# The last four batches of a two-layer decoder in two interleaved halves

### What does this kernel compute?

```python
# retention: queries from x, keys and values from the context
qh = _xpos(q @ Wq); kh = _xpos(k @ Wk, inverse_scale=True); vh = v @ Wv
scores = jnp.einsum('bld,bmd->blm', qh, kh) * mask[None, :, :]
return scores @ vh
...
# feed-forward: xq = round(x * 127 / max|x|) by row, weights ternary
gate = silu(_bitlinear(x, w_gate)); up = _bitlinear(x, w_up)
return _bitlinear(gate * up, w_down)
```

### Which lines change?

- Keys and values of group 4 are made and rotated in a tick of their own (`kv`, tick 58), among group 3's first steps.
- Group 4 is cut into two parts of two batches. Its first part's norm, transposes and queries are put into ticks around the attention of batch 7; all that is left stands in one written list, `TAIL`, in the order in which each engine takes its share of it.
- Norms of group 4: variance plus epsilon on VectorE, one power on GpSimd, the subtraction and multiplication on VectorE; the norm at the end is done by single batches.
- The feed-forward part of batch 3 and the last norm of group 3 are moved into `TAIL`. A first Silu on a spare column stands early in ScalarE's share.
- Some buffers and accumulator banks move (`lA`, `lC`, `lD`, `lE`, `kx1`, `vx1`, `x5r`, the gate and down banks).

```diff
-        LBANKS = {3: (5, 6, 7), 4: (4, 0, 1)}
+        LBANKS = (5, 6, 7)
         def gate_bank(b):
-            return 6 if b < B0[-1] else 2 * (b % 2)
-        def gates_at(g, j):
-            ahead = int(g == LATES[-1])
-            return [B0[g] + k for k in (range(ahead + 1) if j == 0 else (j + ahead,)) if k < N[g]]
+            return 0 if b in (5, 7) else 6
         def down_bank(b):
-            return LBANKS[LATES[b >= B0[-1]]][0]
+            return 4 if b >= B0[-1] else 5
+        def late_of(b):
+            return LATES[b >= B0[-1]]
+        def half(x, h):
+            return x[:, h * TP:(h + 1) * TP]
+        def pair(h):
+            return slice(B0[-1] + 2 * h, B0[-1] + 2 * h + 2)
...
-        SLACK = {"mid": {}, "late": {2: 1, 9: 1, 10: 3, 12: 2, 14: 2, 16: 2, 18: 2, 21: 14}}
+        SLACK = {"mid": {}, "late": {2: 1, 9: 1, 10: 3, 12: 2, 14: 2, 16: 2}}
         at = plan("mid", 0, 4 * LAST[0] + 6, 1, (0, 2))
         at = plan("mid", 1, *max((at[0] + 1, 0), (4 * LAST[1] + 7, 0)), (0, 1, 2))
         at = plan("mid", 2, *max((at[0] + 1, 0), (4 * LAST[2] + 7, 0)), (1,))
-        at = plan("late", 3, *max(at, (T1 + u1(LAST[3]) + 13, 0)), (0, 1))
-        at = max(at, plan("late", 4, T1 + u1(LAST[4]) + 11, 0, (0, 1), FFN_END[3]))
-        TICKS1 = at[0] + 1 - T1
+        at = max(at, (T1 + u1(LAST[3]) + 13, 0))
+        TICKS.setdefault((at[0] + 1, 0), []).append(("tail", "kv", 0))
+        plan("late", 3, *at, (0, 1))
+        END = T1 + u1(NB - 1) + 10
+        for t, k, what, n in ((END - 3, 0, "ln", 0), (END - 2, 1, "norm", 0), (END - 1, 2, "turn", 0), (END, 2, "q", 0)):
+            TICKS.setdefault((t, k), []).append(("tail", what, n))
+        TAIL = (("ln", 1), ("rot", 0), ("scores", 0), ("norm", 1), ("turn", 1), ("whole", 2), ("decay", 0), ("sum", 0),
+                ("product", 3), ("q", 1), ("down", 2), ("round", 3), ("add", 0), ("rot", 1), ("scores", 1), ("norm", 2),
+                ("decay", 1), ("sum", 1), ("plus", 2), ("quant", 0), ("x5T", 0), ("gates", 4), ("silu", 4), ("add", 1),
+                ("whole", 3), ("down", 3), ("gates", 5), ("silu", 5), ("norm", 3), ("quant", 1), ("x5T", 1),
+                ("product", 4), ("round", 4), ("plus", 3), ("ln3", 0), ("gates", 6), ("silu", 6), ("product", 5), ("round", 5),
+                ("whole", 4), ("down", 4), ("end3", 0), ("product", 6), ("gates", 7), ("silu", 7), ("end3", 1),
+                ("round", 6), ("plus", 4), ("whole", 5), ("down", 5), ("end3", 2), ("product", 7), ("round", 7), ("end", 4),
+                ("plus", 5), ("whole", 6), ("down", 6), ("end3", 3), ("end", 5), ("plus", 6), ("whole", 7), ("down", 7), ("end", 6),
+                ("plus", 7), ("end", 7))
+        TICKS[END + 1, 0] = [("tail", *x) for x in TAIL]
+        TICKS1 = END + 2 - T1
...
-                if i == 13 + 2 * N[g]:
-                    rsqrt(g, 2)
+            def root(n, b):
+                pool.wait_ge(s("variance"), n)
+                tt(rstd[:, b], nwt[:, 0, b], mhalf[:, b], ALU.pow).then_inc(s("root"), 1)
+            def tail(what, n):
+                if what == "ln":
+                    root(n + 1, pair(n))
+                if what == "add":
+                    root(n + 3, pair(n))
+                if what == "ln3":
+                    rsqrt(3, 2)
+                if what == "plus" and n >= B0[-1]:
+                    root(n + 1, slice(n, n + 1))
...
+            def tail(what, n):
+                g = LATES[-1]
+                if what == "kv":
+                    pe.wait_ge(s("k1_mul"), 1)
+                    pe.wait_ge(s("vx1"), 1)
+                    mm(bank(LBANKS[1]), wx1[:, 2, :], tokens(cT, g), start=True, stop=True)
+                    mm(bank(LBANKS[2]), wx1[:, 3, :], tokens(cT, g), start=True, stop=True).then_inc(s("pe_k1"), 1)
+                    tiles(g, bank(LBANKS[0]), tokens(cT, g), wx1[:, 4, :], True).then_inc(s("pe_vx1"), 1)
+                if what == "turn":
+                    if n == 0:
+                        for w in range(3):
+                            pe.wait_ge(s1_free[w], (len(q_use) + len(k_use) + 2 - w) // 3)
+                    pe.wait_ge(s("x_norm"), n + 1)
+                    for b in range(2):
+                        m = turn(bank(2 + n)[:, b * P:(b + 1) * P], xt[:, B0[g] + 2 * n + b, :], ident[:])
+                    m.then_inc(s("pe_x4"), 1)
+                if what == "q":
+                    pe.wait_ge(s("x4T"), n + 1)
+                    for w in range(2):
+                        m = mm(half(bank(n), w), wx1[:, w, :], half(tokens(xT, g), n), start=True, stop=True)
+                    m.then_inc(s("pe_q4"), 1)
+                if what == "scores":
+                    pe.wait_ge(s("k1_rot"), 2)
+                    pe.wait_ge(s("q4_rot"), n + 1)
+                    for b in range(2 * n, 2 * n + 2):
+                        c = slice(b * P, (b + 1) * P)
+                        m = mm(bank(2 + n)[:, (b % 2) * P:(b % 2 + 1) * P], kx1[g][:, c], lA[g][:, c], start=True, stop=True)
+                    m.then_inc(s("pe_s4"), 1)
+                if what == "sum":
+                    pe.wait_ge(s("s4"), n + 1)
+                    for b in range(2 * n, 2 * n + 2):
+                        c = slice(b * P, (b + 1) * P)
+                        m = mm(bank(n)[:, (b % 2) * P:(b % 2 + 1) * P], lD[g][:, c], vx1[g][:, c], start=True, stop=True)
+                    m.then_inc(s("pe_o4"), 1)
+                if what == "x5T":
+                    pe.wait_ge(s("x5q4"), n + 1)
+                    for b in range(2):
+                        m = turn(bank(2 + n).bitcast(BF16)[:, b * P:(b + 1) * P],
+                                 half(x5q[g], n)[:, b * P:(b + 1) * P], ident_b[:])
+                    m.then_inc(s("pe_x5T4"), 1)
+                if what == "gates":
+                    pe.wait_ge(s("x5T4"), 1 if n < 6 else 2)
+                    if n == 5:
+                        pe.wait_ge(s("o4"), 2)
+                    gates(n)
+                if what == "down":
+                    down(n)
...
+            def tail(what, n):
+                g = LATES[-1]
+                if what == "kv":
+                    act.wait_ge(s("pe_vx1"), 2)
+                    fn(vx1[g], bank(LBANKS[0]), ACT.Copy).then_inc(s("vx1"), 1)
+                if what == "ln" and n == 1:
+                    fn(sm8[:, 7, 0:1], mhalf[:, 0:1], ACT.Silu)
+                if what == "turn":
+                    act.wait_ge(s("pe_x4"), n + 1)
+                    fn(half(tokens(xT, g), n), half(bank(2 + n), 0), ACT.Copy).then_inc(s("x4T"), 1)
+                if what == "x5T":
+                    act.wait_ge(s("pe_x5T4"), n + 1)
+                    fn(half(x5T[g], n), half(bank(2 + n).bitcast(BF16), 0), ACT.Copy).then_inc(s("x5T4"), 1)
+                if what == "silu":
+                    act.wait_ge(s("gu_scale"), 2 + n // 6)
+                    silu(n, ACT.Silu)
+                if what == "round":
+                    whole(n)
+                if what == "down":
+                    copy_hidden(n)
+                if what == "end3":
+                    act.wait_ge(s("rstd3"), 3)
+                    fn(xt[:, n, :], res[:, n, :], ACT.Identity, bias=shift[:, n:n + 1], scale=rstd[:, n:n + 1])\
+                        .then_inc(s("xn3"), 1)
...
-                if g == LATES[-1]:
-                    dve.wait_ge(s("rstd4"), k + 1)
-                    for b in range(B0[g] + 2, B0[g] + 4):
-                        ts(xt[:, b, :], res[:, b, :], mv[:, b, 0:1], rstd[:, b:b + 1], ALU.subtract, ALU.mult)\
-                            .then_inc(s("xn4_dve"), 1)
+            def variance(bs):
+                for b in range(bs.start, bs.stop):
+                    m = V_.bn_stats(stats[:, b, :], res[:, b, :])
+                link(m)
+                for b in range(bs.start, bs.stop):
+                    m = V_.bn_aggr(mv[:, b, :], stats[:, b, :])
+                link(m)
+                ts(nwt[:, 0, bs], mv[:, bs, 1], EPS, None, ALU.add).then_inc(s("variance"), 1)
+            def centre(n, bs):
+                dve.wait_ge(s("root"), n)
+                for b in range(bs.start, bs.stop):
+                    m = ts(xt[:, b, :], res[:, b, :], mv[:, b, 0:1], rstd[:, b:b + 1], ALU.subtract, ALU.mult)
+                return m
...
+            def quantise(g, j0, n, last):
+                hb4 = slice(B0[g] + j0, B0[g] + j0 + n)
+                link(V_.tensor_reduce(sm8[:, 0, hb4], xt[:, hb4], AX_X, ALU.max, apply_absolute_value=True))
+                link(ts(sm8[:, 1, hb4], sm8[:, 0, hb4], 1e-5, 1.0 / 127.0, ALU.max, ALU.mult))
+                link(V_.reciprocal(sm8[:, 2, hb4], sm8[:, 1, hb4]))
+                for j in range(j0, j0 + n):
+                    b = B0[g] + j
+                    m = ts(x5r[g][:, j * P:(j + 1) * P], xt[:, b, :], sm8[:, 2, b:b + 1], MAGIC,
+                           ALU.mult, ALU.add)
+                link(m)
+                cols = slice(j0 * P, (j0 + n) * P)
```

(183 more changed lines are left out.)

63 lines of the change are left out of this document (16 added, 47 removed).

### Where does the old version spend its time?

The page is one execution under the profiler, slowest core; times in us unless marked ns, Lnnn a source line. Parts: engine busy times, 40 slices in busy tenths (PEclk is TensorE's granted clock), DMA queues, the critical chain, the costliest instruction groups (busy, mean ns, idle before and its releaser), DMA issues.

```text
span 329.7 us, 6843 instructions
## 1 busy us (share of the span) xinstructions
PE 253.7 (77%) x2658; PEld 191.9 (58%) x2658; DVE 209.2 (63%) x534; ACT 147.6 (45%) x275; POOL 72.1 (22%) x107
## 2 busy tenths in 40 slices
PE   3578679989998999798967999999887767652430
PEld 3546667978787988686844666666564434240110
DVE  2855996499657995765544666567475756354662
ACT  5962663376339545425322444453344543202651
POOL 5793000000011001443017473252020002021002
PEclk9967999999999999999978999999999896555555
DMA  7994631543142503444000800013000000000011
GB/s 233 393 258 141 139 67 66 137 104 82 67 129 64 129 34 118 103 115 51 2 1 2 155 2 2 2 40 66 3 0 2 1 2 0 0 0 1 0 32 32
DMA packets 27823, 22.86 MB, mean 69 GB/s; under 512 B 19152, under 2 KB 24400, under 8 KB 27088
## 3 DMA queue, kind: packets, MB, share of 16 engines
q1 hardware_dynamic: 27792, 22.43, 25.9%
HBM read 12.20 MB, written 6.03 MB: 55 GB/s over the span
## 4 chain that ended last, share of the span: by engine, by line
PE 47%; DVE 26%; ACT 13%; issue 8%; POOL 3%; DMA 1%; SPq 1%; ACTq 0%; DVEq 0%; POOLq 0%
DVE arena L1096 6%; ACT arena L899 4%; PE PS L516 4%; PE PS L619 3%; PE PS L696 3%; ACT xt L922 3%; PE PS L592 3%; PE PS L718 2%; PE PS L560 2%; PE PS L611 2%; PE PS L702 2%; PE PS L701 2%; PE PS L561 2%; POOL rstd L443 2%; DVE stats L1155 2%
## 5 line engine op out<-in xcount | busy, mean ns | idle before, releaser
L441 POOL TENSOR_SCALAR shift<-mv 128x3 f32<-128x3 f32 (+2 forms) x15 | 3.6, 241 | 233.3 <-DVE mv L1158 233.3
L1096 DVE TENSOR_TENSOR arena<-PS,arena 64x512 f16<-64x512 f32 x64 | 44.1, 690 | 9.2 <-ACT arena L899 8.0
L899 ACT ACTIVATE arena<-PS 64x512 f16<-64x512 f32 x64 | 37.8, 591 | 25.4 <-PE PS L547 24.9
L978 ACT ACTIVATE PT<-PS 128x512 f32<-128x512 f32 x32 | 19.1, 596 | 35.1 <-PE PS L702 34.9
L922 ACT ACTIVATE xt<-res,shift,rstd 128x128 f32<-128x128 f32 x42 | 17.7, 483 | 32.6 <-POOL shift L444 32.5
L1231 DVE TENSOR_REDUCE rowmax<-PS 128x4 f32<-128x512 f32 x32 | 21.9, 686 | 13.1 <-PE PS L704 12.6
L545 PE MATMUL PS<-xh,w0l 128*128 128x256 f32 x64 | 21.0, 329 | 11.8 <-DVE arena L1096 6.2
L912 ACT ACTIVATE PT<-PS 128x512 f32<-128x512 f32 x32 | 19.1, 598 | 15.8 <-PE PS L576 14.5
L1101 DVE TENSOR_REDUCE rowmax<-PS 128x4 f32<-128x512 f32 x32 | 21.7, 682 | 6.5 <-PE PS L561 6.4
L592 PE MATMUL PS<-V,PT 128*64 128x68 f32 x512 | 22.2, 229 | 1.9 <-DVE On L1125 1.9
L574 PE MATMUL PS<-arena 128*128 128x128 f16 x128 | 23.3, 221 | 0.1
(11 more groups left out here) (209 smaller groups left out, 657.0 us busy)
## 6 DMA issues: line engine op xcount, KB each, us to landing
arena<-arena SPq DMA_DIRECT2D x8, 512.0 KB, 4.9
v_piece<-VN SPq DMA_DIRECT2D x8, 512.0 KB, 2.9
V<-v_piece SPq DMA_DIRECT2D x64, 64.0 KB, 2.5
arena<-k_piece SPq DMA_DIRECT2D x4, 192.0 KB, 4.3
arena<-q_piece SPq DMA_DIRECT2D x4, 192.0 KB, 6.4
q_piece<-VN SPq DMA_DIRECT2D x6, 96.0 KB, 1.7
w<-wk SPq DMA_DIRECT2D x2, 256.0 KB, 3.4
w<-wq SPq DMA_DIRECT2D x2, 256.0 KB, 4.5
```

The lines of the kernel that those rows point to most:

```text
L899: m = fn(dst[:, a], src[a * 64:(a + 1) * 64], ACT.Copy)
L1096: m = tt(lower[:, a], src[a * 64:(a + 1) * 64], upper[:, a], ALU.subtract)
```

### How long did it take before?

| | before |
|---|---|
| time, median of 3 runs | 331.38 us (329.28 to 332.88) |
| the profiled execution, and its span | 331.54 us, 329.7 us |
| busy share: PE, DVE, ACT, POOL | 77%, 63%, 45%, 22% |
| chain that ended last: PE, DVE, ACT, issue, POOL | 47%, 26%, 13%, 8%, 3% |

### Did it help?

Run time went down by 4.1%.

| | before | after |
|---|---|---|
| median | 331.39 us (329.28 to 332.88, 4 runs) | 317.06 us (315.59 to 319.23, 4 runs) |
| ratio | | 0.959, 95% interval 0.954 to 0.964 |
| profiled execution, span | 331.54, 329.7 us | 315.59, 312.9 us |
| tail: last attention output to last normalising operation, starts | 271.48 to 325.82: 54.3 us | 272.93 to 310.58: 37.7 us |

What follows compares the result with a forecast made beforehand. The prediction took the serial tail after the last attention output as the bound, no engine being its limit. Tail 54.3 to 41 us, attention 2.5 us later: 331.4 + 2.5 - 13.3 = 320.6 us; predicted 320.5, range 314 to 327.5 us.

Steps and rivals of the forecast that it cites:

- three ways in which the change shortens the tail: Tail: group 4's norm stops waiting behind batch 3's hidden product, keys and values leave, two halves run offset; no separate sizes.
- The offset: Tail: two halves of two batches run offset, one's TensorE steps and GpSimd roots covering the other's VectorE steps; no size.
- VectorE's list in the tail: VectorE's operations after the last attention output, estimated to sum to about 31 us.
- the waits of the written order: Tail: waits for first scores and sums, then the last batch's round, transposes, down product and norm; walked to 41 us.
- The later attention: Ahead of the tail: 3 to 4 us of added TensorE and VectorE work ends the attention about 2.5 us later.
- The late first norm: Start of the tail: group 4's statistics, 4.2 us after the last attention output behind batch 3's hidden product, start at once.
- Leave the tail: Group 4's keys and values are taken out of the serial chain after the last attention output; no separate size.
- The norm: Group 4's norms: GpSimd roots of 1.7 us per norm become one operation; all centring goes to VectorE.
- The other side: Attention delayed 6 us and one fixed order waiting for the other half: tail 51 us or more, 334 us; no separate chance.

### Why was the prediction right?

**The main cause.** The prediction named three ways in which the change shortens the tail, the stretch from the last attention output to the last normalising operation, and gave them no sizes. The one that made the largest part is the cut into two halves: one half's TensorE steps and GpSimd roots run under the other's VectorE work, because each engine waits for its own half only. With all operations as in the changed kernel and the halves' steps written directly one behind the other, the tail was 40.3 us and the time 321.5 us; when each engine then had to wait for both halves, from the rotation on, the tail was 47.1 us and the time 328.3 us. VectorE's waits for roots, queries, scores, sums and the first Silu grew by just those 6.8 us. With the first half also started behind the attention the tail was 51.3 us and the time 331.3 us, that of the kernel before: the gain was gone, with keys and values still outside the tail and the short root still in place. Across these kernels, waiting for both halves costs 6.8 to 8.7 us of tail and starting the first half late 2.3 to 4.2 us. In the tail VectorE's idle time fell from 25.5 us before to 7.1 us in the changed kernel, while its work grew from 28.8 to 30.5 us. The Trainium skill's page "Perfetto Trace Analysis" advises under "Optimization Strategy" to find the gaps on the engine that one optimises for, and says that, where the most contended engine changes over time, interleaving those stretches may help. The trace agrees, with VectorE's idle time of 25.5 us before and 7.1 us after.

**The offset.** The prediction spoke of halves that run offset. The offset order is the smaller part, 2.6 us of tail (40.3 to 37.7 us) and 4.4 us by the medians. Without it the kernel took 321.5 us, well inside the forecast range of 314 to 327.5 us, so that the forecast came true does not test it.

**The sum.** The prediction had the tail go from 54.3 to 41 us and the attention end 2.5 us later, 320.6 us in all; measured 37.7 us, 1.5 us later in the two profiles, and 317.06 us. VectorE's list in the tail was sized at 31 us and measured at 30.5. The term that was too large is the waits of the written order: 10 us by the prediction's sum (41 less 31), 7.1 measured. A term that the sum did not have is what stands behind the start of the last normalising operation: 3.9 us before, 2.3 us after. The later attention is not resolved: with keys and values back in the tail it ended at 272.4 us, only 0.6 us earlier than in the changed kernel, and other kernels with nearly the same work ahead of it ended it as late as 278.0 us.

**The late first norm.** The prediction named 4.2 us between the last attention output and the first statistics. In the changed kernel it is 0.3 us. Putting batch 3's product back ahead of the statistics cost 2.7 us of tail (3.1 us by the medians), not 4: the product is VectorE work that has to be done anyway, and behind the statistics it fills a part of VectorE's waits.

**Keys and values.** "Leave the tail" was right, and it is the dearest part when undone alone: putting them back by halves lengthened the tail by 4.9 us, of which 2.4 us is VectorE's own work and 2.0 us a wait for the second half's keys, and the median by 3.0 us to 320.1 us.

**The norm.** One power instead of four GpSimd operations took 0.7 instead of 1.7 us. With four operations put back the tail was 1.6 us longer; with seven such roots at about 0.7 us more of GpSimd each (11.65 for 6.61 us of busy time), most of them lie under VectorE's work. The time was 3.6 us longer by the medians. 0.9 us more of waiting stood ahead of the tail, at the first half's first root (1.74 for 0.81 us); the rest is not resolved. The last norm by single batches shortened the way from the last down product's addition to the last centring from 3.7 to 1.7 us in the traces; the split of this last norm was not tried alone, and neither was the early Silu.

**The parts do not add.** Keys, batch 3's product and the four-operation root cost 4.9, 2.7 and 1.6 us of tail when each was undone alone on the changed kernel, 9.2 us added up (9.7 us by the medians). On the kernel that hands on four batches at a time, these three, the early Silu and the single-batch last norm, undone together, cost only 4.3 us (4.4 us by the medians). Why is not shown: VectorE's idle time in the tail did not absorb them, it rose from 19.1 to 24.1 us. So the share of each part depends on what else is undone. The way from four batches at a time to offset halves is 13.7 us of tail with the other parts in place; the kernel before with the cut into halves alone was not run. With everything undone the tail was 55.6 us against 54.3 us and the time 1.0% above the kernel before, with the operations still in halves, so the parts close the account and the moved buffers and banks are not needed to explain it.

**The other side.** The prediction's way to 334 us, one written order in which each engine waits for the other half, did not occur, as in the changed kernel the steps wait for their own half. But it is real: a fixed order with waits for both halves gave tails of 47.1 and 51.3 us and 328 to 331 us in all.

### What carries over to other kernels?

When the tail of a kernel is a chain in which every engine idles half of the time, cut the data in two and let each engine wait for its own half only: that hand-over was worth 6.8 us of tail here, the exact order of the halves 2.6 us more. Afterwards one engine is the limit (VectorE, busy 30.5 of 37.7 us), and work taken off it or moved ahead of the tail paid more than without the cut: three parts, each undone alone on the changed kernel, add up to 9.2 us of tail, and five undone together cost 4.3 us where all four batches are handed on at once. Judge such changes by the stretch in the profile, since time ahead of the tail moved by several us between kernels that do the same work there (272.9 to 277.4 us). But look at the whole time as well: the early start shortened the tail by 2.3 us where the halves are handed on singly, and the median not at all.

### What did the runs show of the hardware?

- TensorE's clock in the tail was mostly at its lower level (0.50, 1.2 GHz). In the changed kernel it was 0.71 on average from 280 to 288 us, after TensorE had been busy 5.7 of 8 us from 272 to 280 us, and the second half's four score matmuls took 0.68 us where the first half's had taken 1.19 us. With waits for both halves the granted clock stayed at 0.50 through the whole tail, and TensorE was busy 19.5 us where the same order with waits by halves needed 17.9, at 0.58 on average. Some of the hand-over's 6.8 us may be the clock's, by these busy times about 1.6 us (an estimate); no run here separates it.
- The table load for Silu took 1.28 us. In the kernel before it stood between the gate matmuls and the first Silu; in the changed kernel it runs from 272.3 us, beside VectorE's first statistics. The Trainium skill's page "ScalarE: Activation LUTs", under "What ACT_TABLE_LOAD costs", gives about 1283 ns for the load and about 1380 ns for a drain. The trace agrees on the first; of the drain it shows nothing, as in the changed kernel the load starts 0.01 us after the activation before it and the next activation 0.02 us after the load.
- Halving an operation is cheap on VectorE: a multiplication from the accumulators took 0.69 us on 128x512 and 0.41 to 0.42 us on 128x256, so two halves cost some 0.15 us more than the whole.
